# Hybrid eight-stage network, attention 1: score masks issued in pairs, and the maxima's items dealt differently over a step

## The edit

- In `scores`, the two products of a pair come first, then their two masks. Each score without a mask still signals at its own product.
- Of the items, two neighbouring "d" items of one run are made in the same way: the products of both, then the masks of both (`part`). Other items are made as before.
- `parts` deals a step's items differently: for up to six, two behind the first scores and up to two behind the last ones, the rest behind `values`; with seven, three behind the first; with eight or more, three and three. A leading "z" comes on top of the first run. Four items were split 2, 2, 0 and now are 2, 0, 2; three were 1, 1, 1 and are 2, 0, 1; five were 2, 2, 1 and are 2, 1, 2.
- From group 2 on, the item "n" of the first half stands two full pieces later in the list.

ScalarE follows `parts` in its own order too; VectorE takes the items in the order of the list.

```diff
@@ -430,7 +430,7 @@
-            plan(diagonal(gg, 0) + [("n", gg, 0)] + full(gg) + diagonal(gg, 1) + [("n", gg, 1)],
+            plan(diagonal(gg, 0) + full(gg)[:2] + [("n", gg, 0)] + full(gg)[2:] + diagonal(gg, 1) + [("n", gg, 1)],
                  range(t0 + 3, t0 + 15), (4, 4, 3, 3, 3, 3, 4, 4, 5, 5, 1, 1))
@@ -445,8 +445,11 @@
-            k = (len(x) + 2) // 3
-            return x[:k], x[k:2 * k], x[2 * k:]
+            z = 1 if x and x[0][0] == "z" else 0
+            m = len(x) - z
+            k = z + (2 if m < 7 else 3)
+            j = len(x) - min(2 if m < 8 else 3, max(0, len(x) - k))
+            return x[:k], x[k:j], x[j:]
@@ -520,21 +523,29 @@
-            def scores(t, j):
+            def scores(t, js):
                 gg, c, n = STEPS[t]
                 c0, w = width(t)
-                h0, nh_ = slots(t)[j]
-                e = SLOT_OF[t] + j
                 if n == 0:
                     pe.wait_ge(s0_nd, 32 * (2 * gg + c + 1))
-                wait(pe, s0_e, e - 2)
-                o = bank(3 + e % 3)[:, 0:nh_ * w].rearrange("p (h q) -> p h q", h=nh_)
-                ins = pe.matmul(o, kst[:, gg // G0, P * n:P * n + P], qst[gg % 2][:, c, h0:h0 + nh_, c0:512],
-                                start=True, stop=True)
+
+                def out(j):
+                    nh_ = slots(t)[j][1]
+                    return bank(3 + (SLOT_OF[t] + j) % 3)[:, 0:nh_ * w].rearrange("p (h q) -> p h q", h=nh_)
+
+                for j in js:
+                    h0, nh_ = slots(t)[j]
+                    wait(pe, s0_e, SLOT_OF[t] + j - 2)
+                    ins = pe.matmul(out(j), kst[:, gg // G0, P * n:P * n + P], qst[gg % 2][:, c, h0:h0 + nh_, c0:512],
+                                    start=True, stop=True)
+                    if n < 4 * c:
+                        ins.then_inc(s0_s, 1)
                 if n >= 4 * c:
-                    ins = pe.matmul(o[:, :, 0:P], ident_bf[:, :], causalT_bf.unsqueeze(1).to_broadcast([P, nh_, P]),
-                                    start=False, stop=True, skip_group_check=True)
-                ins.then_inc(s0_s, 1)
+                    for j in js:
+                        nh_ = slots(t)[j][1]
+                        pe.matmul(out(j)[:, :, 0:P], ident_bf[:, :],
+                                  causalT_bf.unsqueeze(1).to_broadcast([P, nh_, P]),
+                                  start=False, stop=True, skip_group_check=True).then_inc(s0_s, 1)
@@ -555,6 +566,42 @@
+            def diagonal_products(x):
+                _, gg, c, r, h, n = x
+                w = P * (r + 1)
+                wait(pe, s0_af, AT[x] - 2)
+                pe.wait_ge(s0_qd, 192 * (gg + 1))
+                for k in range(n):
+                    pe.matmul(heads(x)[:, k, :], qst[gg % 2][0:96, c, h + k, P * r:P * r + P],
+                              kst[0:96, gg // G0, 512 * c:512 * c + w], start=k == 0, stop=True,
+                              skip_group_check=True)
+
+            def diagonal_mask(x):
+                _, gg, c, r, h, n = x
+                w = P * (r + 1)
+                pe.matmul(heads(x)[:, :, w - P:w], ident_bf[:, :],
+                          causal_bf[:, :].unsqueeze(1).to_broadcast([P, n, P]), start=False, stop=True,
+                          skip_group_check=True).then_inc(s0_a, 1)
+
+            def part(xs):
+                i = 0
+                while i < len(xs):
+                    if xs[i][0] != "d":
+                        item(xs[i])
+                        i += 1
+                        continue
+                    k = 2 if i + 1 < len(xs) and xs[i + 1][0] == "d" else 1
+                    for x in xs[i:i + k]:
+                        diagonal_products(x)
+                    for x in xs[i:i + k]:
+                        diagonal_mask(x)
+                    i += k
@@ -621,23 +656,19 @@
-                for j in own[:2]:
-                    scores(t, j)
-                for x in first:
-                    item(x)
+                if own[:2]:
+                    scores(t, own[:2])
+                part(first)
                 if 0 < t <= N_STEP:
                     values(t - 1)
-                for x in second:
-                    item(x)
-                for j in own[2:]:
-                    scores(t, j)
-                for x in third:
-                    item(x)
+                part(second)
+                if own[2:]:
+                    scores(t, own[2:])
+                part(third)
```

More of the change, by code:

```diff
@@ L556, in values, with heads @@
                 ins.then_inc(s0_pv, 1)
+            def heads(x):
+                _, gg, c, r, h, n = x
+                w = P * (r + 1)
+                return bank(AT[x] % 3)[:, 0:n * w].rearrange("p (h k) -> p h k", h=n)
+            def diagonal_products(x):
[8 more added lines that the diff above has]
+            def diagonal_mask(x):
+                _, gg, c, r, h, n = x
+                w = P * (r + 1)
+                pe.matmul(heads(x)[:, :, w - P:w], ident_bf[:, :],
[14 more added lines that the diff above has]
+                    i += k
             def item(x):
@@ L566, in item @@
                               xt(L * b + 512 * k, 512))
[L567 to L578, removed]
                 elif x[0] == "f":
@@ L623, in s0_pe @@
             pe.wait_ge(s0_pad, 4)
-            for x in PLAN[-1][2:]:
-                item(x)
+            part(PLAN[-1][2:])
             for t in range(N_STEP + 2):
```

## What the kernel has to compute

```python
def _L0_attn_a_ref(x_bld, Wq, Wkv_down, Wk_up, Wv_up, Wout):
    B, L, D = (2, 256, 128)      # L is 1024 as called here
    H, HD = (16, 64)
    q_blhd = jnp.einsum('bld,dhk->blhk', x_bld, Wq)
    latent_bll = jnp.einsum('bld,dc->blc', x_bld, Wkv_down)
    k_blhd = jnp.einsum('blc,chk->blhk', latent_bll, Wk_up)
    v_blhd = jnp.einsum('blc,chk->blhk', latent_bll, Wv_up)
    attn = jnp.einsum('bqhd,bkhd->bhqk', q_blhd, k_blhd) / jnp.sqrt(jnp.asarray(HD, dtype=x_bld.dtype))
    l = x_bld.shape[1]
    mask = (jnp.arange(l)[None, :] <= jnp.arange(l)[:, None])[None, None]
    neg_inf = jnp.finfo(attn.dtype).min
    attn = jax.nn.softmax(jnp.where(mask, attn, neg_inf), axis=-1)
    y_blhd = jnp.einsum('bhqk,bkhd->bqhd', attn, v_blhd)
    return jnp.einsum('bqhd,hdo->bqo', y_blhd, Wout)

x = x + _L0_attn_a_ref(_layernorm(x, axis=-1), ...)
...                              # seven more blocks, which the change leaves alone
```

## The kernel as it stood

| | |
|---|---|
| time, median of 3 | 2025.33 us (2019.01 to 2029.76) |
| the profiled execution: its own time | 2027.12 us |
| its span | 2025.3 us |
| mean granted TensorE clock | 0.951 |
| TensorE matmul (PE) busy | 1784.8 us, 88% |
| TensorE weight load (PEld) busy | 1215.2 us, 60% |
| VectorE (DVE) busy | 1596.5 us, 79% |
| ScalarE (ACT) busy | 1192.3 us, 59% |
| GpSimd (POOL) busy | 955.7 us, 47% |

### One profiled run, no edit

How to read it: one execution, slowest core, us unless ns; L and a number is a source line. 1 busy time by engine, 2 the same in 40 slices (tenths; PEclk the granted TensorE clock), 3 DMA queues, 4 the chain that set the end, 5 groups by cost and what they waited for, 6 DMA issues and landing times.

```text
span 2025.3 us, 33172 instructions
## 1 busy us (share of the span) xinstructions
PE 1784.8 (88%) x12499; PEld 1215.2 (60%) x12499; DVE 1596.5 (79%) x2099; ACT 1192.3 (59%) x2056; POOL 955.7 (47%) x386
## 2 busy tenths in 40 slices
PE   6899999887798987799999888889887777899999
PEld 5444454446455656677887555555555555678887
DVE  4566656528698988678876899999999999887777
ACT  2355444533697843446655667767777766655554
POOL 3266655612197951010000288878889889600000
PEclk9799999989799988799999999999999999999999
DMA  3111112000122220101100000000001000111000
GB/s 89 33 33 33 33 33 50 16 12 1 45 84 94 94 68 1 35 28 37 32 16 1 1 2 2 1 1 2 2 1 33 1 2 1 33 32 32 17 16 22
DMA packets 39555, 53.98 MB, mean 27 GB/s; under 512 B 6179, under 2 KB 22790, under 8 KB 39398
## 3 DMA queue, kind: packets, MB, share of 16 engines
q1 hardware_dynamic: 38870, 50.82, 9.0%
q10 hardware_dynamic: 528, 1.05, 0.2%
HBM read 37.83 MB, written 1.18 MB: 19 GB/s over the span
## 4 chain that ended last, share of the span: by engine, by line
PE 54%; issue 18%; DVE 18%; POOL 5%; ACT 3%; DMA 1%; SPq 0%; DVEq 0%; ACTq 0%; POOLq 0%; PEldq 0%
PE ps L46 10%; PE ps L47 9%; PE ps L48 9%; DVE negm L2724 7%; PE ps L1697 3%; PE ps L532 3%; PE ps L548 3%; PE ps L581 2%; PE ps L573 2%; DVE AF L2731 2%; PE ps L1685 2%; PE ps L2636 1%; POOL AR_plain L2529 1%; PE ps L2553 1%; DVE AF L825 1%
## 5 line engine op out<-in xcount | busy, mean ns | idle before, releaser
L2724 DVE TENSOR_REDUCE negm<-ps 128x64 bf16<-128x1024 f32 x256 | 301.8, 1213 | 20.1 <-PE ps L2627 20.0
L2529 POOL TENSOR_TENSOR AR_plain<-AF 128x2048 f32<-128x2048 f32 x64 | 261.7, 4094 | 31.5 <-ACT AF L2680 31.3
L46 PE MATMUL ps<-XH,AR 128*128 128x512 f32 x616 | 255.9, 415 | 23.4 <-DVE XL L251 5.9
L2688 ACT ACTIVATE AF<-ps 128x1024 f32<-128x1024 f32 x192 | 196.4, 1023 | 133.1 <-PE ps L2636 131.8
L755 POOL TENSOR_TENSOR AF<-AF 128x2048 f32<-128x2048 f32 (+3 forms) x52 | 184.7, 3551 | 179.1 <-ACT AF L695 176.2
L47 PE MATMUL ps<-XL,AR 128*128 128x512 f32 x616 | 245.5, 399 | 0.0
L48 PE MATMUL ps<-XH,AR 128*128 128x512 f32 x616 | 245.4, 398 | 0.0
L695 ACT ACTIVATE AF<-ps 128x512 f32<-128x512 f32 (+1 forms) x304 | 154.0, 576 | 147.4 <-PE ps L532 69.0
L2636 PE MATMUL ps<-negm,ident_bf 128*128 128x512 bf16 x512 | 161.3, 398 | 81.0 <-DVE negm L2724 80.6
L2731 DVE TENSOR_REDUCE AF<-AF 128x128 f32<-128x2048 f32 x96 | 218.4, 2275 | 0.0
L285 POOL TENSOR_SCALAR var_eps<-mv 128x8 f32<-128x8 f32 x10 | 4.2, 420 | 355.3 <-DVE mv L262 355.2
(11 more groups left out here) (329 smaller groups left out, 4199.2 us busy)
## 6 DMA issues: line engine op xcount, KB each, us to landing
AF<-scan_c_rows SPq DMA_DIRECT2D x32, 512.0 KB, 3.7
AR<-AR SPq DMA_DIRECT2D x96, 128.0 KB, 2.4
AF<-in_L_ffn_Wg_dram SPq DMA_DIRECT2D x21, 256.0 KB, 2.7
AF<-in_L_ffn_Wu_dram SPq DMA_DIRECT2D x21, 256.0 KB, 3.1
AF<-in_L_ffn_Wd_dram SPq DMA_DIRECT2D x21, 256.0 KB, 3.8
AF<-in_L_attn_a_Wq_dram SPq DMA_DIRECT2D x1, 512.0 KB, 4.0
AF<-in_L_attn_a_Wout_dram SPq DMA_DIRECT2D x1, 512.0 KB, 8.9
lnt<-in_L_ffn_W_fc_dram SPq DMA_DIRECT2D x2, 256.0 KB, 6.9
```

Source lines behind the costliest of these rows:

```text
L46: pe.matmul(out, ah, bh, start=start, stop=False)
L2529: pool.tensor_tensor(p6[m % 3].rearrange("p (j q i) -> p j q i", j=HJ, i=2), e6[m % 4].rearrange("p (j q i) -> p j q i", j=HJ, i=2), w6i[: ...
L2688: act.activation(o[:, :, q0:q0 + 2 * SUB], bank(2 * (j % 3), 2).rearrange("p (j c) -> p j c", j=HJ), ACT.Exp).then_inc(s6_e, 1)
L2724: dve.tensor_reduce(negm6[:, j % 4, :], bank(2 * (j % 3), 2).rearrange("p (j q i) -> p q j i", j=HJ, i=2), mybir.AxisListType.XY, ALU.max, ...
```

## Expected

TensorE was taken to bound attention 1. Narrow masks 7, wider masks 1, later maxima 4 and new split 1 summed to 13 us, of which 12 were kept: 2013 us, between 2003 and 2024.

## Measured

The kernel needs nearly the same time, 0.29% less.

The changed kernel takes 2020.12 us (median of 22 runs, 2015.49 to 2024.48) against 2026.03 us before (22 runs, 2019.01 to 2030.83). The ratio is 0.9971 with a 95% interval of 0.9961 to 0.9981: 5.9 us less, about half of the 12 us that were forecast. The profiled execution took 2020.16 us, its span 2018.3 us at a mean granted clock of 0.950.

A forecast was written before the change was run, and what follows sets the result against it.

The forecast's parts named there:

- TensorE bounds attention 1: In attention 1, TensorE is busy 47.69 of 50 us, so what its own sequence loses is paid in full.
- A pair of masks saves 0.06 us on TensorE: Two products then two masks hide one stationary load: 0.06 us a pair, 128 pairs at most, about 7 us.
- The wider masks give 1 us: Masks wider than 128 columns cover more of a load themselves, so pairing them was given 1 us.
- The strongest way to the other side: A pair's first score or diagonal piece is readable 0.24 us later: 23 us back, 2036 us; slower given 0.06.
- The later maxima give 4 us: Two full pieces before the first half's transposed maxima remove 4 of 5.0 us waiting for VectorE's count.
- The new split gives 1 us: Items between a step's last scores and the next step's first return 1 us of TensorE's idle time over the stage.

## Review

### Why half of the forecast gain came

The kernel went from 2026.0 to 2020.1 us, 5.9 less; 2013 us was forecast, 12 less. **The main cause of the missing half is that the pairing of products and masks, forecast as the largest gain (8 us of 13), gains nothing and costs time.** Put into the kernel before alone, it made it 9.3 us slower (ratio 1.0046, 1.0030 to 1.0063). The changed kernel without its pairing was 9.5 us faster than before (0.9953, 0.9937 to 0.9968), the whole change 5.9 us (0.9971, 0.9961 to 0.9981). The whole gain is that of the new split of the items and the later maxima, which gave 9.5 us where 5 was forecast; that the time still fell inside the stated range of 2003 to 2024 us is owed to them and not to the step that carried the forecast.

These last two intervals touch. By whole times the pairing's cost inside the change can be next to nothing or some 7 us; a saving of 8 us is excluded. The traces, one of each kernel, narrow it: the table has the time from the first exponential of the second group of heads (step 12 of 96) to the last one of attention 1 (step 95).

| kernel | ratio to before | steps 12 to 95, us |
|---|---|---|
| before | 1 | 314.0 |
| new split | 0.9984 | 309.4 |
| later maxima | 0.9983 | 309.0 |
| both | 0.9953 | 304.2 |
| both, diagonals paired | 0.9967 | 306.6 |
| both, scores paired | 0.9951 | 307.0 |
| the change: both, all paired | 0.9971 | 306.8 |
| all paired alone | 1.0046 | 319.1 |
| all paired, later maxima | 1.0027 | 316.5 |

The steps of the argument, in turn:

- *TensorE bounds attention 1, so what its own sequence loses is paid in full, 8 us for the pairing: this is the step that failed.* The pairing cost 9.3 us alone and 3.6 us on top of the other two parts. TensorE was busy for 47.69 of 50 us, but part of its pace is set by round trips: in this program a product may write a bank only when ScalarE or VectorE has read it, and these start only when the last instruction on the bank, the mask, is through. With the pairing the weight loads of the scores waited longer for ScalarE, 31.2 us instead of 16.3 where it is the only change, and 41.9 us instead of 29.2 on top of the other parts (92 to 430 us of each trace).
- *A pair of masks saves 0.06 us on TensorE, about 7 us in all: right as TensorE's own time, and none of it was won.* From the traces' start times at the full clock, a 512-column product behind a mask takes 0.317 us to its mask and the mask 0.038 to the next product, 0.71 us for two; paired it is 0.317, 0.230, 0.066 and 0.028, 0.64 us. The changed kernel has 105 pairs of two narrow masks, 7 us as an estimate. Steps 12 to 95 hold 85 of these pairs in the kernel with the pairing alone, 6 us at this rate, and still took 5.0 us longer than before; so some 11 us of waiting came in. On top of split and maxima it is 86 pairs and 2.7 us more, so some 9 us of waiting.
- *The wider masks give 1 us: not found at the scores.* Two scores with masks of 256 columns take, at their shortest, 0.63 us from the first product to the instruction behind the last mask with the new split alone, and 0.66 us paired in the change.
- *The strongest way to the other side, that the first bank of a pair is readable later, is what happened.* It was given a small chance and priced at 23 us; 9.3 us of loss and some 7 us of unused saving make 16 us of it in the old split, and about 11 us in the new one (3.6 us between the two ratios and 7 us unused).
- *The later maxima give 4 us: right in size.* Alone they gave 3.4 us (ratio 0.9983, 0.9969 to 0.9997), and their wait for the first half's count fell from 5.0 to 1.9 us.
- *The new split gives 1 us: too small.* Alone it gave 3.2 us (ratio 0.9984) and 4.6 us in steps 12 to 95. In the old split, four items left nothing between the last two scores of a step and the first two of the next, four scores in a row over three banks. With the new one the two products of a two-score step start 0.45 us apart instead of 0.68. But over the stage the scores' weight loads waited more for ScalarE (31.3 us instead of 16.3), and what fell was the waiting of the full pieces for VectorE (5.2 us instead of 22.0). Which of these is the gain was not separated.

How the pairing gives back its saving is seen in a step of two scores of 256 columns and two heads each, behind the last two scores of a step of 384 columns. PE and ACT of the kernel before (L532 score, L535 mask, L695 exponential):

```profile
199.06 0.34 PE L532 MATMUL ps<-AR 128*128 128x384 f32 x1
199.24 0.23 PE L535 MATMUL ps<-AF,ident_bf 128*128 128x128 bf16 x1
199.28 0.42 PE L532 MATMUL ps<-AR 128*128 128x384 f32 x1
199.51 1.89 ACT L695 ACTIVATE AF<-ps 128x384 f32<-128x384 f32 x4 [1.78 <-PE ps L535]
199.55 0.23 PE L535 MATMUL ps<-AF,ident_bf 128*128 128x128 bf16 x1
199.59 0.48 PE L532 MATMUL ps<-AR 128*128 128x512 f32 x1
199.91 0.28 PE L535 MATMUL ps<-AF,ident_bf 128*128 128x256 bf16 x1
200.05 0.49 PE L532 MATMUL ps<-AR 128*128 128x512 f32 x1
```

The same scores with the pairing alone (L536, L543, L723):

```profile
201.58 0.52 PE L536 MATMUL ps<-AR 128*128 128x384 f32 x2
201.93 0.29 PE L543 MATMUL ps<-AF,ident_bf 128*128 128x128 bf16 x2
202.03 0.47 PE L536 MATMUL ps<-AR 128*128 128x512 f32 x1
202.20 0.87 ACT L723 ACTIVATE AF<-ps 128x384 f32<-128x384 f32 x2 [1.71 <-PE ps L543]
202.74 0.49 PE L536 MATMUL ps<-AR 128*128 128x512 f32 x1 [0.24 <-ACT AF L723]
203.08 0.39 PE L543 MATMUL ps<-AF,ident_bf 128*128 128x256 bf16 x2
203.48 1.09 ACT L723 ACTIVATE AF<-ps 128x512 f32<-128x512 f32 x2 [0.41 <-PE ps L543]
```

Before, ScalarE begins 0.45 us behind the first product and does four exponentials without a pause. Paired, it begins 0.62 us behind it, since the second product stands in front of the first mask. So it frees the first bank later, and the fourth product starts 0.71 us behind the third instead of 0.46. The third score's mask stands behind that wait. ScalarE therefore idles 0.41 us although the third product was long done, and comes late again at the next bank. Over the 14 steps of two scores in steps 12 to 95 the two products start 0.84 us apart on average (0.68 before), and the first exponential starts 1.58 us behind the first product (0.91 before).

A further kernel shows how much hangs on the mask's place. With the first two scores of a step put back to product, mask, product, mask in the kernel with the pairing alone, the loss was 4.7 us instead of 9.3 (ratio 1.0023, 1.0007 to 1.0038) and steps 12 to 95 took 315.6 us instead of 319.1. The two products stayed 0.84 us apart, but the first exponential came 1.05 us behind the first product. So the pairing of the first two scores, with the late start of ScalarE behind it, is about half of the loss, as far as these intervals tell (the other one is 1.0030 to 1.0063).

With the new split, two full pieces stand between the two pairs of scores, and between the last scores of a step and the first of the next; the distance of the two products is then 0.51 us on average instead of 0.84 (0.45 without the pairing). So the pairing and the old split harm each other: put into the kernel with the pairing and the later maxima, the new split gained 11 us (from ratio 1.0027 to 0.9971), and 3 us alone. The pairing still costs 2.7 us in steps 12 to 95.

Ahead of step 12 the pairing of the diagonal pieces costs some 2 us more. There TensorE runs at a granted clock of 0.50, the lower of its two levels (1.2 GHz), in much of the stretch, so that a 512-column product and its mask take about twice as long (0.67 us from piece to piece against 0.36), and no other work stands between the pieces. The timeline of VectorE, kernel before (L825 reduces a diagonal piece, L576 is its mask):

```profile
45.17 6.86 DVE L825 TENSOR_REDUCE AF<-ps 128x4 f32<-128x512 f32 x11 [4.69 <-PE ps L576]
```

and after (L856 and L587):

```profile
46.91 1.29 DVE L856 TENSOR_REDUCE AF<-ps 128x4 f32<-128x512 f32 x2 [3.70 <-PE ps L587]
48.62 1.16 DVE L856 TENSOR_REDUCE AF<-ps 128x2 f32<-128x512 f32 x2 [0.42 <-PE ps L587]
50.23 1.02 DVE L856 TENSOR_REDUCE AF<-ps 128x1 f32<-128x384 f32 x2 [0.45 <-PE ps L587]
51.80 1.16 DVE L856 TENSOR_REDUCE AF<-ps 128x1 f32<-128x384 f32 x2 [0.56 <-PE ps L587]
53.38 1.89 DVE L856 TENSOR_REDUCE AF<-ps 128x1 f32<-128x512 f32 x3 [0.42 <-PE ps L587]
```

Before, TensorE and VectorE kept the same pace: the eleven pieces came one behind the other, TensorE waited for no bank, and VectorE was through in 6.86 us. After, the pieces arrive in twos, and each engine waits for the other: VectorE stands 1.85 us between the pairs, the weight loads of the diagonal products wait 2.1 us for a bank that it has yet to read, and the eleven take 8.36 us from the first to the end. Of the ten kernels traced, the five with unpaired diagonals took 17.1 to 18.3 us from the first diagonal product to the first exponential, and the five with paired ones 18.9 to 20.3 us, though the stretches at the lower clock differ somewhat from one trace to the next.

Two things stay open. Whether the scores' or the diagonals' pairing costs more is not settled by the times of whole runs: with only the diagonals paired the ratio is 0.9967 (0.9951 to 0.9983), with only the scores paired 0.9951 (0.9935 to 0.9968). And why the diagonals' pairing costs 2.4 us inside steps 12 to 95 was seen only as a sum, not followed to one wait; nor was why the two pairings together cost no more there (2.7 us) than the scores' alone (2.9 us).

### What to carry to other kernels

A busy share of 95% does not say that time taken out of an engine's sequence is won: follow each bank from its last write to its reader and back, and ask whether a reordering lets the reader start later. Grouping like instructions can save TensorE time (0.07 us a pair here), but it puts the next product, with any wait that it has for a bank, in front of what releases the current one; with three banks in turn it lost more than it saved. Where the independent work stands between such pairs decided more than the grouping (3.2 us alone, 11 us with the pairing), and parts of a change that touch one chain of waits have to be timed alone and together.

### What the runs showed of the hardware

At the full clock a 128-column mask between 512-column products costs 0.125 us: 0.038 us from its start to the next product, and 0.087 us by which that product takes longer to the instruction behind it (0.317 against 0.230 us). The 0.087 us is read here as the part of the next weight load that the mask does not cover; no run separates it. The groups of weight loads (PEld) in the kernel before, busy us and mean ns of one:

```profile
L532 PEld LDWEIGHTS ps<-AR 128*128 128x128 f32 x304 | 58.0, 200 | 34.7 <-ACT AF L695 17.6 <-DMA AR<-AR 7.1 <-issue 6.5
L535 PEld LDWEIGHTS ps<-AF,ident_bf 128*128 128x128 bf16 x176 | 17.2, 98 | 29.9 <-issue 20.0
```

A load of 128 f32 columns takes 0.200 us in these records and one of bf16 0.098 us. Products of only 128 columns, each with its own f32 load, start 0.11 us apart, and two bf16 masks of 128 columns 0.066 us apart. The Trainium skill, page "TensorE: Matmul & The Clock Gate", section "LDWEIGHTS (loading the stationary operand)", has a load take its columns divided by 1.2 in ns, 107 ns for 128 as an estimate from that page. The 0.11 us apart agrees with it; the records' 0.200 us is nearly twice that. Its section "Weight-path perf modes — Fast Weight Load (FWL) and DoubleRow" states about twice the speed for loads of 128 columns whose type isn't FP32. The loads' 0.200 against 0.098 us bear it out; 0.11 against 0.066 us from product to product and from mask to mask point the same way.

The order of a product and a mask on TensorE can break up another engine's work: at the lower clock, granted 0.50, VectorE's eleven reductions went from 6.86 us to 8.36 us by it.
